# The first weights folded as float32 products, the first norm and projection in halves of 256 rows, and another order of loads and calls

**Profile.** One profiled execution on the slowest core, in us unless ns is written; L12 is line 12 of the kernel. 1 busy time (PEld: TensorE's weight loads), 2 busy tenths in 40 slices (PEclk: granted clock), 3 DMA queues, 4 the chain that ended last, 5 costly groups with the idle time before them and its releaser, 6 DMA issues.

```text
span 1124.2 us, 20446 instructions
## 1 busy us (share of the span) xinstructions
PE 1108.2 (99%) x7145; PEld 1013.3 (90%) x7145; DVE 838.9 (75%) x1982; ACT 737.8 (66%) x1569; POOL 638.5 (57%) x511
## 2 busy tenths in 40 slices
PE   8999999999999999999999999999999999999997
PEld 8999899999999999999999999999999999888996
DVE  7776767777777777777777777777777777986677
ACT  4657766666666666666666666666666666776673
POOL 3226666555655565555555655565556555868656
PEclk9999999999999999999999999999999999999999
DMA  3023312121212121212121212121212112121101
GB/s 128 1 66 76 95 38 53 38 62 38 52 38 60 38 52 36 61 38 52 38 60 39 52 39 62 39 52 39 62 38 52 38 43 57 39 66 57 38 20 57
DMA packets 44773, 56.55 MB, mean 50 GB/s; under 512 B 6016, under 2 KB 26624, under 8 KB 44672
## 3 DMA queue, kind: packets, MB, share of 16 engines
q1 hardware_dynamic: 44528, 54.72, 19.5%
q10 hardware_dynamic: 144, 0.52, 0.2%
HBM read 17.47 MB, written 4.19 MB: 19 GB/s over the span
## 4 chain that ended last, share of the span: by engine, by line
PE 92%; POOL 3%; DVE 2%; issue 2%; ACT 1%; POOLq 0%; DVEq 0%; ACTq 0%
PE ps_m L430 56%; PE ps_s L430 22%; PE ps_t L555 11%; PE ps_t L436 1%; PE ps_m L468 1%; PE ps_m L613 1%; DVE acc L1596 1%; DVE ps_s L1556 0%; POOL wqk_lo L2112 0%; POOL rstd L2035 0%; DVE pT_lo L1563 0%; POOL qk_lo L2112 0%; DVE stats L1434 0%; POOL work L2067 0%; POOL work L2071 0%
## 5 line engine op out<-in xcount | busy, mean ns | idle before, releaser
L2067 POOL TENSOR_TENSOR work<-work,rope 128x512 f32<-128x512 f32 x128 | 167.0, 1305 | 223.6 <-DMA work<-work 223.6
L1563 DVE TENSOR_TENSOR pT_lo<-ps_t,pT_hi 128x512 fp32r<-128x512 f32 (+3 forms) x408 | 210.7, 550 | 30.8 <-ACT pT_hi L1072 28.5
L1072 ACT ACTIVATE pT_hi<-ps_t 128x512 fp32r<-128x512 f32 (+3 forms) x408 | 182.8, 489 | 65.8 <-PE ps_t L555 65.6
L1556 DVE CUSTOM_DVE_ANT_0 ps_s<-ps_s,causal 128x128 f32<-128x128 f32 (+7 forms) x272 | 203.3, 767 | 6.7 <-PE ps_s L430 4.2
L2071 POOL TENSOR_TENSOR work<-work 128x512 f32<-128x512 f32 x128 | 167.5, 1308 | 10.0
L2078 POOL TENSOR_TENSOR qk_lo<-work,qk_hi 128x512 fp32r<-128x512 f32 x128 | 162.9, 1293 | 13.8 <-ACT qk_hi L1029 13.8
L1596 DVE SCALAR_TENSOR_TENSOR acc<-ps_m,rinv,acc 128x256 f32<-128x256 f32 x272 | 118.3, 478 | 66.2 <-PE ps_m L430 66.1
L1023 ACT ACTIVATE work<-ps_m,bqk 128x512 f32<-128x512 f32 x128 | 88.8, 694 | 114.0 <-PE ps_m L430 113.9
L1065 ACT ACTIVATE prob_b<-ps_s,nmax 128x640 f32<-128x640 f32 (+3 forms) x136 | 130.3, 958 | 20.7 <-DVE nmax L1556 17.4
L430 PE MATMUL ps_s<-qk_hi 128*128 128x384 f32 (+5 forms) x384 | 140.8, 367 | 0.0
L1517 DVE SCALAR_TENSOR_TENSOR work<-ps_m,bqk,rope 128x512 f32<-128x512 f32 x128 | 95.4, 746 | 50.7 <-ACT work L1023 50.7
(11 more groups left out here) (199 smaller groups left out, 2826.1 us busy)
## 6 DMA issues: line engine op xcount, KB each, us to landing
work<-work SPq DMA_DIRECT2D x256, 128.0 KB, 2.3
acc<-in_x_tiles SPq DMA_DIRECT2D x8, 256.0 KB, 5.8
wst<-in_L_ffn_wq SPq DMA_DIRECT2D x16, 128.0 KB, 2.5
wst<-in_L_ffn_wk SPq DMA_DIRECT2D x16, 128.0 KB, 2.4
wo_st<-in_L_ffn_wo SPq DMA_DIRECT2D x16, 128.0 KB, 2.1
x_rows<-acc SPq DMA_DIRECT2D x4, 512.0 KB, 3.5
wst<-in_L_ffn_wv SPq DMA_DIRECT2D x8, 256.0 KB, 2.8
wst<-in_L_ffn_we SPq DMA_DIRECT2D x8, 256.0 KB, 2.8
```

The source lines that it names most:

```text
L1072: act.activation(pT_hi[:, slots, cols], t_bank(u, i, j)[:, 0:size * P].rearrange("p (j q) -> p j q", q=P), ACT.Copy).then_inc(t_hi.sem, t_ ...
L1556: dve.tensor_tensor_reduce(s, s, causal[:, T - (i + 1) * P:T], -1.0, ABOVE_ALL, ALU.add, ALU.min, accum_out=nmax[:, u % 2, i:i + 1]).then_ ...
L1563: dve.tensor_tensor(pT_lo[:, slots, cols], t_bank(u, i, j)[:, 0:size * P].rearrange("p (j q) -> p j q", q=P), pT_hi[:, slots, cols].bitcas ...
L2067: pool.tensor_tensor(qs[:, x % 2, :], qs[:, x % 2, :], sin_t[:, c * CH:(c + 1) * CH], ALU.mult).then_inc(sin_done.sem, sin_done.up(u, x))
```

**Old kernel.**

| what | value |
|---|---|
| median of 3 runs | 1125.69 us |
| the profiled execution: time, span | 1126.08 us, 1124.2 us |
| TensorE (PE) busy | 1108.2 us, 99% |
| VectorE (DVE) busy | 838.9 us, 75% |
| ScalarE (ACT) busy | 737.8 us, 66% |
| GpSimd (POOL) busy | 638.5 us, 57% |
| share of PE in the chain that ended last | 92% |
| granted TensorE clock, mean | 0.999 |

**Task.**

```python
xn = layernorm(x) * gamma + beta
q, k, v = xn @ Wq, xn @ Wk, xn @ Wv            # 256 -> 256 each
x1 = layernorm(x + (softmax(causal(q @ k.T / 16)) @ v @ Wo + x))
h  = layernorm(x1) * ln1_w + ln1_b
q, k, v = h @ wq + bq, h @ wk + bk, h @ wv + bv   # 16 heads of 128, rotary q and k
x2 = x1 + softmax(causal(q @ k.T / sqrt(128))) @ v @ wo + bo
g  = layernorm(x2) * ln2_w + ln2_b
comb = top-2 gate of softmax(g @ w_gate), E = 4
m  = sum_e comb[e] * (gelu(g @ we1[e] + be1[e]) @ we2[e] + be2[e])
out = layernorm(x1 + (x2 + m))
```

**Modification.** The first weights are no longer split: folds 3 and 4 multiply the loaded float32 weights directly (4 matmuls each in place of 12), and the factor 1/16 moves to the splitting of the result. The first norm and its transposes, affine step, split and projection of q are done in two halves of 256 rows (`half_*`, `project_half`), and the first two q projections go to the two banks of `ps_t`. There are four warm-up groups of three transposes in place of nine. The columns of vectors are loaded from ScalarE's queue ahead of the weights; the second half of the weights is loaded ahead of rows 512 to 1023. At the end, bias be2 of experts 3 and 2 is added by GpSimd for the last chunk (before: only expert 3 of it), VectorE adding it for experts 0 and 1; the low part of the last expert's middle is made in halves; ScalarE writes tiles 0 and 1 of the last four. The order of calls in `start` and `ends` changes on all engines.

```diff
@@ TensorE
             def fold_product(m):
                 x, y = ((0, 1), (2, 3))[m - 3]
                 out = take_bank("fold", m)
-                pe.wait_ge(fold_lo[x], 1)
-                if m == 3:
-                    pe.wait_ge(fold_lo[y], 1)
-                else:
-                    pe.wait_ge(op_lo, 1)
+                pe.wait_ge(w_attn_ld[m - 3], 16)
                 for i in range(KD):
                     for d in range(KD):
-                        last = product(out[:, i * D:(i + 1) * D], (pT_hi[:, x, part], pT_lo[:, x, part]),
-                                       (pT_hi[:, y, whole], pT_lo[:, y, whole]), d == 0, d == KD - 1)
+                        last = pe.matmul(out[:, i * D:(i + 1) * D], attn_st[:, x, d * D + i * P:d * D + (i + 1) * P],
+                                         attn_st[:, y, d * D:(d + 1) * D], start=d == 0, stop=d == KD - 1)
+            def half_transpose(g):
+                for k in range(KD):
+                    for t in (2 * g, 2 * g + 1):
+                        if k == 0:
+                            pe.wait_ge(rows_dve.sem, rows_dve.at(0, 0, t))
+                        last = pe.transpose(ps_s[:, KD * g + k, t % 2 * P:(t % 2 + 1) * P], rows[:, t, k * P:(k + 1) * P],
+                                            ident[:, :])
...
+            def project_half(x, g):
+                cols = slice(g * CH // 2, (g + 1) * CH // 2)
+                pe.wait_ge(fold_lo[3], 1)
+                for k in range(KD):
+                    if g == 0:
+                        pe.wait_ge(half_lo, k + 1)
+                    else:
+                        pe.wait_ge(hT_lo_dve.sem, hT_lo_dve.at(0, 0, k))
+                    part = slice(x * P, (x + 1) * P)
+                    last = product(ps_t[:, x, cols], (wo_hi[:, k, part], wo_lo[:, k, part]), hT(0, k, cols),
+                                   k == 0, k == KD - 1)
...
                 warm(2)
+                fold_product(3)
                 warm(3)
-                warm(4)
-                fold_product(3)
-                warm(5)
-                warm(6)
-                warm(7)
-                warm(8)
-                ln_transpose(0, 0)
+                half_transpose(0)
+                half_transpose(1)
                 fold_product(4)
-                project_q(0, 0)
-                project_q(0, 1)
+                project_half(0, 0)
+                project_half(1, 0)
+                project_half(0, 1)
+                project_half(1, 1)
+                project_v(0, 0)
+                project_v(0, 1)
+                scores(0, 0)
                 ln_transpose(0, 1)
-                project_v(0, 0)
-                scores(0, 0)
-                project_v(0, 1)
                 scores(0, 1)
                 scores(0, 2)
...
@@ expert_out on TensorE: the last expert waits for halves
-                pe.wait_ge(mid_lo_done.sem, mid_lo_done.at(b, 2 * u + 1))
+                if (b, u) != LAST_EXPERT:
+                    pe.wait_ge(mid_lo_done.sem, mid_lo_done.at(b, 2 * u + 1))
                 for g in range(2):
                     n = 2 * u + g
+                    if (b, u) == LAST_EXPERT:
+                        pe.wait_ge(last_lo[g], 1)
@@ ScalarE
             def load_weights():
+                act.dma_start(vec[:, :], A["vectors"]).then_inc(vec_ld, 16)
                 act.dma_start(attn_st[:, 0:2, :], A["attn_w"][:, 0:2, :]).then_inc(w_attn_ld[0], 16)
...
-                high_fold(0)
-                high_fold(1)
-                high_fold(2)
-                high_proj()
                 high_fold(3)
-                ln_affine(0, 0)
+                half_affine(0)
+                half_affine(1)
                 high_fold(4)
...
+            def tail_rows():
+                act.wait_ge(tail_nmr, 1)
+                act.wait_ge(stored[1].sem, stored[1].at(0))
+                for t in TAIL[0]:
+                    ins = act.activation(out_st[:, TC + t, :], acc[:, 1, TC + t, :], ACT.Identity,
+                                         bias=nmr[:, 1, t:t + 1], scale=rstd[:, 1, 0, t:t + 1])
+                ins.then_inc(tail_rows_done[0], 1)
@@ VectorE
-                ln_stats(0, 0)
-                low_fold(0)
-                low_fold(1)
-                ln_apply(0, 0)
-                low_fold(2)
-                ln_stats(0, 1)
-                low_fold(3)
-                split_first(0)
-                low_fold(4)
+                half_stats(0)
+                half_stats(1)
+                half_apply(0)
+                half_apply(1)
+                low_fold(3)
+                half_split(0)
+                half_split(1)
+                low_fold(4)
+                ln_stats(0, 1)
+                low_first(0, 0)
+                low_first(0, 1)
                 ln_apply(0, 1)
...
+            def half_split(g):
+                cols = slice(g * CH // 2, (g + 1) * CH // 2)
+                for k in range(KD):
+                    if g == 0:
+                        dve.wait_ge(half_f, k + 1)
+                        dve.tensor_copy(hT_hi[:, 0, k, cols], hf[:, k, cols]).then_inc(half_hi, 1)
+                        dve.wait_ge(half_hi, k + 1)
...
+                    last = dve.tensor_tensor(hT_lo[:, 0, k, cols], hf[:, k, cols], hT_hi[:, 0, k, cols].bitcast(F32),
+                                             ALU.subtract)
...
@@ mix on VectorE: the bias is left out for two experts of the last chunk
-                if (b, u) != LAST_EXPERT:
+                if (b, c) != (BATCH - 1, NC - 1) or e not in SCALED:
@@ GpSimd
+            def low_last(g):
+                b, u = LAST_EXPERT
+                cols = slice(g * CH // 2, (g + 1) * CH // 2)
+                for i in range(2):
+                    pool.wait_ge(mid_hi_done.sem, mid_hi_done.at(b, 2 * u + i))
+                    ins = pool.tensor_tensor(mid_part(1, u, i)[:, cols], gelu[:, i, cols],
+                                             mid_part(0, u, i)[:, cols].bitcast(F32), ALU.subtract)
+                ins.then_inc(last_lo[g], 1)
...
+                add_x1(0, 0)
+                add_x1(0, 1)
+                ln_low(4, 1)
                 add_row(1, 0)
                 low_mid(0, 0)
+                ln_power(5, 0)
                 low_mid(0, 1)
-                ln_power(5, 0)
-                ln_low(4, 1)
...
@@ SyncE
                 load_x(0, 0)
-                load_columns()
+                load_rest()
                 load_x(0, 1)
-                load_rest()
...
```

More of the change, by code:

```diff
@@ L224, in build @@
         fold_mm = event("fold_mm", [(3,), (4,)])
[L225 to L228, removed]
+        fold_hi = {m: sem(f"fold_hi_{m}") for m in (3, 4)}
+        fold_lo = {m: sem(f"fold_lo_{m}") for m in (3, 4)}
+        half_var = sem("half_var")
+        half_rstd = sem("half_rstd")
+        half_mm = sem("half_mm")
+        half_f = sem("half_f")
+        half_hi = sem("half_hi")
+        half_lo = sem("half_lo")
         ln_links = Steps(sem("ln_links"))
@@ L310, in build @@
         mixed = event("mixed", mids)
-        bias_scaled = sem("bias_scaled")
-        bias_added = sem("bias_added")
+        bias_scaled = event("bias_scaled", [(e,) for e in SCALED])
+        bias_added = event("bias_added", [(e,) for e in SCALED])
         tile_mm = sem("tile_mm")
+        last_lo = [sem(f"last_lo{g}") for g in range(2)]
+        tail_nmr = sem("tail_nmr")
         tile_mixed = sem("tile_mixed")
@@ L382, in build, with q_bank @@
         shared = {}
+        def q_bank(u, x):
+            return ps_t[:, x, :] if u == 0 and x < 2 else m_bank("q", u, x)
         def m_bank(*use):
@@ L506, in project_v @@
                 out = take_bank("v", s, g)
-                if s == 0 and g == 0:
+                if s == 0:
                     pe.wait_ge(fold_lo[4], 1)
-                if s < 2 and g % 2 == 0:
+                if (s, g) == (0, 0):
+                    pe.wait_ge(half_lo, KD)
+                elif (s, g) == (0, 1) or s < 2 and g % 2 == 0:
                     await_hT(s, g // 2)
@@ L683, in start @@
                 scores(0, 4)
+                transposes(0, 2)
+                transposes(0, 3)
+                first_outputs(0, 0, 0)
+                scores(0, 5)
                 project_v(0, 3)
[L685 to L688, removed]
                 first_outputs(0, 0, 1)
@@ L692, in start @@
                 scores(0, 6)
+                transposes(0, 5)
                 ln_transpose(1, 1)
                 scores(0, 7)
-                transposes(0, 5)
                 project_q(1, 0)
@@ L699, in start @@
                 first_outputs(0, 1, 0)
+                project_q(1, 2)
                 scores(1, 0)
+                transposes(0, 7)
                 scores(1, 1)
+                project_v(1, 0)
+                project_q(1, 3)
                 scores(1, 2)
-                project_q(1, 2)
-                transposes(0, 7)
-                project_v(1, 0)
+                transposes(1, 0)
+                first_outputs(0, 1, 1)
```

(265 more changed lines are left out.)

517 lines of the change are left out of this document (248 added, 269 removed).

**Forecast.** TensorE, busy for 99% of the span, was taken as the bound. Opening 2 - 0.3, norm wait 0.5, last expert 0.5 and last rows 0.3 sum to 3.0 us won: 1122.7 us, range 1120.3 to 1125.3 us.

**Effect.** The kernel needs nearly the same time, 0.35% less.

The changed kernel takes 1121.74 us, median of 5 runs (1121.43 to 1122.84); the kernel before took 1125.69 us beside it (5 runs, 1125.26 to 1126.53). The ratio is 0.9965, 95% interval 0.9954 to 0.9976: 3.95 us faster. The profiled execution took 1121.74 us with a span of 1119.9 us.

A forecast was written before the change was run, and what follows sets the result against it.

The forecast's parts named there:

- The opening wins 2 us less 0.3 us: Opening: four half projections of q end near 17.2 us, 2 us won; VectorE may give back about 0.3 us later.
- A fold costs 0.9 to 1.9 us: Opening: a float32 fold, at 0.22 to 0.48 us per 256-column product, takes 0.9 to 1.9 us, against 1.43 us before.
- The wait of 1.4 us for the low part of the norm is in the ends, 0.5 us won: Ends: TensorE's one 1.4 us wait for GpSimd's low part of the norm moves with the new order, 0.5 us won.
- The last expert 0.5 us: Ends: the last expert's product waited 0.53 us for 2.54 us of GpSimd work, which halves shorten; 0.5 us won.
- the last rows 0.3 us: Tail: the last rows, 1.59 us on VectorE, are shared with ScalarE; 0.3 us won.
- The reordered calls may open new waits of some 5 us: Opening and ends: TensorE newly waits on VectorE's or GpSimd's queue, some 5 us, giving 1128 us; slower by over 0.2%: 0.08.

**Why the prediction was right, and where it was not.**

The forecast was 1122.7 us, faster, within 1120.3 to 1125.3 us; it came to 1121.74 us.

**The main cause.** About two thirds of the gain are in the opening: with the ends put back to the old order and the opening as changed, the kernel was 2.7 of the 3.95 us faster (1123.08 us against 1125.82 us); the other 1.2 us are in the ends. In the opening VectorE reaches the first split at 11.59 in place of 14.56 us, as 2.1 us of statistics of the second chunk no longer stand ahead of it, and TensorE, which before waited for the split, works through; its first two projections of q end at 16.12 in place of 19.17 us. Only in that order are the fifteen surplus warm-up transposes a cost: put back into the changed kernel they cost 1.9 us by the medians (1123.63 us; 1.6 us without the runs of a granted clock of 0.997 or less), taken out of the kernel before they won 0.2 us, within the noise (1125.38 against 1125.58 us), since TensorE then waited for VectorE. With halves and float32 folds both undone, and only the order, the loads, the fewer warm-ups and the new ends kept, the kernel won 2.3 us (1123.25 us), some 1.2 us of it by the ends. So order, loads and fewer warm-ups bring about 1.1 us of the opening's 2.7 us, and halves and float32 folds the rest between them: undone alone they cost 0.2 us (1121.98 us) and 0.7 us (1122.43 us), together 1.5 us. The intervals of these medians reach 1.1 to 1.5 us to either side, so the sizes of these parts are estimates. Which part the later statistics, the earlier first rows of x (3.64 in place of 5.93 us) and the separate banks each have in VectorE's lead was not taken apart.

**"The opening wins 2 us less 0.3 us."** The direction and the bound were right, the size too small: 2.7 to 2.8 us of lead are there from 30 to 54 us, and with the ends put back to the old order the kernel was 2.7 us faster than before (1123.08 us). The projections were forecast to end at 17.2 us and ended at 16.12 us. Of the 1.1 us, 0.7 us are the start of fold 3, which I put at 9.3 us from a warm-up pace of 0.196 us and which was at 8.59 us (4.97/29 = 0.171 us each). That part is chance: TensorE reached its faster pace at 6.9 us in that execution, and with the same opening and the old ends, where it came at 8.2 us, fold 3 started at 9.20 us and the projections ended at 16.72 us. The other 0.4 us were lost by rounding upwards: from fold 4's end near 14 us, 24 matmuls of 0.12 us reach 16.9 us and not 17.2 us. That the first split would be ready when fold 4 ends I took without a reason; it was, and the reason is VectorE's new order.

**"A fold costs 0.9 to 1.9 us."** Right: 1.73 us, dearer by 0.30 us than three float32r products. The float32 fold wins nothing on TensorE; undone alone it left the projections 0.28 us later, with warm-ups 0.35 us longer, and the time at 1122.43 us.

**"The wait of 1.4 us for the low part of the norm is in the ends, 0.5 us won."** This step failed. The wait is at 135 us, and the changed kernel has another of 1.2 us, at 115 us, in its place. I had read it off a list of waits without its time. The order of the ends does not set it: with only the fifteen transposes taken out of the kernel before it was 0.2 us. And it can swallow a gain of the opening: with the changed kernel's first norm made whole again neither wait was there, and its start, 0.93 us later, was made good by 930 us (1121.98 us). The ends won nevertheless, through waits I had not looked at: 2.0 us between 970 and 1045 us, most of them for VectorE, became 1.0 us.

**"The last expert 0.5 us, the last rows 0.3 us."** The first is right: the wait of 0.53 us is gone. The tail behind TensorE's last product shrank by 0.15 us (7.40 to 7.25 us), half of what I counted: its last link, GpSimd's power for the last tile and VectorE's row after it, is not shared with anyone. That the ends came to 1.3 us in all, the forecast's 0.5 + 0.5 + 0.3, is luck: a wrong term and a right sum.

**"The reordered calls may open new waits of some 5 us."** They did not: TensorE's waits after the start fell from 5.25 to 3.25 us, by its gaps in the two traces.

**What to carry to other kernels.**

When a start is filled with dummy work, ask of each piece whether it fills a wait or makes one: take it out before and after a reorder, as its price can be nothing in one order and up to 1.9 us in the other. In an in-order queue, look for work of a later chunk that stands ahead of the first result the bound engine needs. Undo parts of a change together as well as one by one: two parts that relieve the same queue can hide each other's worth, here 0.2 and 0.7 us alone and 1.5 us together. And place each wait in time before counting on it.

**What the runs showed of the hardware.**

**TensorE's pace doubles at a moment that varies from run to run.** All kernels begin their warm-up transposes at 3.61 or 3.62 us, with equal instructions. Windows of 1 us of TensorE (busy, count, granted clock, DMA) from the changed kernel, then from the changed kernel with the first weights split again:

```profile
6.00:7.00 1.00, 1.00 (x6) 1.00 0.99 401
7.00:8.00 1.00, 1.00 (x12) 1.00 1.04 407
```

```profile
6.00:7.00 1.00, 1.00 (x6) 1.00 0.99 404
7.00:8.00 1.00, 1.00 (x8) 1.00 1.03 401
```

```profile
988.00:991.00 3.00, 3.00 (x12) 0.55 0.00 0
```

```profile
988.00:991.00 3.00, 2.99 (x17) 1.00 0.00 0
```

Before it fell, TensorE had run the expert gate's 16 float32 products of 4 columns and then waited 0.33 us; in the changed kernel's trace the same products and the same wait stand without a fall. The kernel with the weights split was 0.7 us ahead of the changed kernel at 935 us and 0.7 us behind it at 1025 us: 1.4 us went there, more than most of the effects measured here. The times point the same way. The two traced runs with the fall have a mean granted clock of 0.997 and the six without it 0.998 or 0.999; of the 19 runs of the kernel before at 1125.82 us, the six with 0.996 or 0.997 took 1126.87 to 1127.84 us and the other thirteen 1125.40 to 1126.17 us. None of the changed kernel's five runs was below 0.998, two of five were with the first norm whole and three of five with the weights split. Without such runs these two kernels are at 1121.31 us (three runs) and 1121.38 us (two runs), no slower than the changed kernel's 1121.74 us, and the one with both undone is at 1123.15 us (nine runs). Comparisons of so few runs are a hint and not a proof.

**The first rows of x landed earlier with less issued beside them.** Before, ScalarE's queue issued 512 KB of weights at 0.74 us, together with the first 256 KB of x, and VectorE had its rows at 5.93 us. With 34 KB of vectors issued first and the weights at 1.18 us, it had the first two tiles at 3.64 us and waited until 6.64 us for the next two. That the weights had delayed the rows is argued and not shown, as no run here changed the loads alone. The Trainium skill, "DMA: Bandwidth & Descriptors", section "Issuing engines are not separate DMA queues", says that DMAs of different engines run on the same 16 DMA engines and interleave; the traces agree with it: before, the weights and the first rows were both issued at 0.74 us, the weights took 5.3 us to land and VectorE had the rows at 5.93 us.
